# Attention and mixture of experts on one core: the last attention period in lists of its own, and the second batch's gate steps placed anew

## The edit

Six things are done.

- The last attention period gets lists of its own (`LAST`), one for each engine, with the order of attention units and of batch 0's stage-C steps written out. Its transposed scores use four banks instead of three (the fourth is `BK[3]`).
- Batch 1's steps are placed by `SECOND`, at other half experts than before, and the gate arithmetic is cut into seven steps instead of three.
- For batch 1, ScalarE computes the sums of squares (`Square` with `accum_out`), multiplies by the reciprocal root, and copies out the transposed gate rows; all three were VectorE's. For batch 0 VectorE keeps them, and takes over the copies `ot` and one of `h2h`.
- The two gates are computed from the difference of the two largest logits with `Tanh`, where before all logits went through `Exp`. A `Silu` on a dummy is issued before the last `o_copy`.
- The first gate row of chunk 0 is spread by a matmul into a PSUM bank (`ROW_0`) rather than written to DRAM and read back. TensorE waits for the gate rows only before its first up product.
- `gg` has four buffers instead of two. The residual sum x + y goes from VectorE to GpSimd, and the banks of gate and up products are swapped.

```diff
+LAST = {
+    "pe": """
+    p0.0 attn0 v10- v11- t1 p0.1 p1.0 attn1 wo0 p1.1 wo1 p2 p3 v0 p4.0 p4.1 v1 p5.0 p5.1 o1 v2 v3 p6.0
+    p6.1 htr0 v4 p7.0 htr1 v5 o0 p7.1 p8.0 logits p8.1 p9.0 v6 v7 p9.1 p10 v8 p11 v9 gtr0 gtr1 v10 v11
+    """.split(),
+    "act": """
+    x0.0 x0.1 v11- x0.2 x0.3 x1.0 x1.1 x1.2 x1.3 x2.0 x2.1 x3.0 x3.1 x4.0 x4.1 x4.2 x4.3 x5.0 x5.1 x5.2
+    x5.3 v3 x6.0 x6.1 x6.2 x6.3 h2t0 x7.0 x7.1 h2t1 x7.2 x7.3 x8.0 x8.1 x8.2 x8.3 x9.0 x9.1 tanh x9.2
+    x9.3 x10.0 x10.1 x11.0 x11.1
+    """.split(),
+    "dve": """
+    ot0 t1 ot1 sum0 stats0 sum1 stats1 mean norm0 norm1 o1 o0 h2h0 lo0 first equal lead rest second sums
+    gates h2h1 lo1 grow0 grow1
+    """.split(),
+}
+SECOND = {
+    "pe": {3: "attn0 attn1", 5: "wo0 wo1", 13: "htr0", 14: "htr1", 16: "logits", 26: "gtr0 gtr1"},
+    "act": {4: "ot0 ot1", 6: "square0", 7: "square1", 11: "norm0", 12: "norm1", 14: "h2t0 h2h0", 15: "h2t1",
+            16: "h2h1", 21: "tanh", 27: "grow0 grow1"},
+    "dve": {5: "sum0", 6: "sum1", 17: "first", 18: "equal", 19: "lead", 21: "rest", 22: "second", 23: "sums",
+            24: "gates", 26: "lo0", 28: "lo1"},
+}
+ROOT = 8
-        C_AT = {"act": ((2, 2, 13, 13, 14, 14, 16), (3, 4, 17, 18, 19, 20, 23)),
-                "dve": ((2, 2, 3, 3, 3, 4, 4, 6, 6, 7, 8, 8, 11, 11),
-                        (5, 6, 8, 9, 10, 14, 15, 19, 21, 22, 24, 25, 27, 28)),
-                "root": (3, 11),
-                "pe": ((0, 2, 2, 6, 6, 7, 11, 11), (2, 4, 5, 15, 16, 21, 26, 26))}
+NTB, NTB_LAST = 3, 4
+NGG = 4
-        A_BANKS, U_BANKS = (BK[0], BK[1]), (BK[4], BK[5])
+        A_BANKS, U_BANKS = (BK[4], BK[5]), (BK[0], BK[1])
+        ROW_0 = BK[3]
+        T_LAST = [tb[(NU * (NG - 1) + k) % NTB][:, :] for k in range(NTB)] + [BK[3]]
+            def c_square(c):   # ScalarE
...
+                        act.activation(h2[:, k, :], y[:, k, :], ACT.Square, scale=HID ** -0.5,
+                                       accum_out=rms[:, k:k + 1]).then_inc(c_sq, 1)
+            def c_norm(c):   # ScalarE
...
+                        last = act.activation(h2[:, k, :], y[:, k, :], ACT.Copy, scale=rms[:, k:k + 1])
-            def c_exp(b, X):
+            def c_tanh(b, X):
                 act.wait_ge(c_sh, b + 1)
-                act.activation(ex[:, :, :], lg[:, :, :], ACT.Exp).then_inc(c_ex, 1)
+                act.activation(half_t[:, :], lead[:, :], ACT.Tanh, scale=0.5).then_inc(c_ex, 1)
+            last_period(NG - 1)
+            act.activation(warm[:, :], warm[:, :], ACT.Silu)
             o_copy(NG - 1, 1)
@@ VectorE, chunk
-                    if m % 2 == 0:
-                        dve.wait_ge(ld_b[e % 4], 32 * ch + 16 * (e // 4 + 1))
+                    gates = wbc[e % 4][:, :]
+                    if first and e == 0:
+                        gates = ROW_0
+                        dve.wait_ge(d_row, 1)
+                    elif m % 2 == 0:
+                        dve.wait_ge(ld_b[e % 4], 32 * ch + 16 * (e // 4 + 1) - (16 if e % 4 == 0 else 0))
@@ TensorE, before and in chunk 0
-            pe.wait_ge(c_lo, 2)
-            pe.wait_ge(c_gc, 2)
+            pe.wait_ge(c_lo, 1)
+                        elif which:
+                            pe.wait_ge(c_gc, m + 1)
+                        if first and m == which == 0:
+                            pe.wait_ge(one_row, 2)
+                            pe.wait_ge(c_gc, 1)
+                            pe.matmul(ROW_0, row_0[:, :], gate_wt[0][:, 0:C2], start=True, stop=True).then_inc(d_row, 1)
```

More of the change, by code:

```diff
@@ L250, in build_program @@
         sw = [sb(f"sw{i}", [P, C2], F, s_c) for i in range(2)]
[L251 removed]
+        gg = [sb(f"gg{i}", [P, C2], F, s_c) for i in range(NGG)]
         gh = [sb(f"gh{i}", [P, C2], FR, s_c) for i in range(4)]
@@ L448, in chunk @@
             def chunk(ch, first=False):
-                for e in range(E):
-                    if not (first and e < 4):
+                for e in range(1 if first else 0, E):
+                    if not (first and e <= 4):
                         sp.wait_ge(d_sw, 2 * E * ch + 2 * (e - 4) + 2)
@@ L564, in period @@
                                            pattern=[[0, some], [1, P]], channel_multiplier=-1).then_inc(k_done, 1)
-                    if last and s == C_AT["root"][0]:
+                    if last and s == TC - 1:
                         c_root(0)
             def c_root(b):
+                r = rms[:, T * b:T * (b + 1)]
+                if b == 1:
+                    pool.wait_ge(c_sq, T)
+                    pool.tensor_scalar(r, r, EPS, None, ALU.add).then_inc(c_var, 1)
                 pool.wait_ge(c_var, b + 1)
-                r = rms[:, T * b:T * (b + 1)]
                 pool.tensor_tensor(r, r, m_half[:, :], ALU.pow).then_inc(c_rms, 1)
@@ L583, in chunk @@
                         pool.wait_ge(d_dn, 2 * E * ch + m - 3)
-                    pool.tensor_tensor(gl[m % 4][:, :], gg[m % 2][:, :], gh[m % 4][:, :].bitcast(F),
+                    pool.tensor_tensor(gl[m % 4][:, :], gg[m % NGG][:, :], gh[m % 4][:, :].bitcast(F),
                                        ALU.subtract).then_inc(d_lo, 1)
-                    if first and m == C_AT["root"][1]:
+                    if first and m == ROOT:
                         c_root(1)
+                    if m == E:
+                        pool.wait_ge(c_y, ch + 1)
+                        xs = x[:, bass.ds(TC * ch, TC), :].rearrange("p t d -> p (t d)")
+                        ys = y[:, bass.ds(TC * ch, TC), :].rearrange("p t d -> p (t d)")
+                        pool.tensor_tensor(xs, xs, ys, ALU.add).then_inc(d_x, 1)
             chunk(0, first=True)
@@ L719, in o_copy, with c_ot_copy, step @@
                 act.copy(o_sb[c][:, :], o_acc[:, :]).then_inc(o_cp, 1)
-            def c_ot(c):
+            def c_ot_copy(c):
                 def step(b, X):
                     act.wait_ge(c_tr, 4 * b + c + 1)
-                    act.copy(ot[b][:, C2 * c:C2 * (c + 1)], X[c]).then_inc(c_cp, 1)
+                    act.copy(ot[b][:, C2 * c:C2 * (c + 1)], X[c]).then_inc(c_ot, 1)
+                return step
+            def c_square(c):
+                def step(b, X):
+                    act.wait_ge(c_y, 2 * b + c + 1)
+                    for i in range(TC * c, TC * (c + 1)):
+                        k = T * b + i
+                        act.activation(h2[:, k, :], y[:, k, :], ACT.Square, scale=HID ** -0.5,
+                                       accum_out=rms[:, k:k + 1]).then_inc(c_sq, 1)
+                return step
+            def c_norm(c):
+                def step(b, X):
+                    act.wait_ge(c_rms, b + 1)
+                    for i in range(TC * c, TC * (c + 1)):
+                        k = T * b + i
+                        last = act.activation(h2[:, k, :], y[:, k, :], ACT.Copy, scale=rms[:, k:k + 1])
+                    last.then_inc(c_h, 1)
                 return step
@@ L755, in unit, with last_period, period @@
                 p0 = REP * s % NPB + heads[0]
-                src = tb[v % NTB][:, 0:w * len(heads)].rearrange("p (k n) -> p k n", k=len(heads))
+                src = t_bank(v)[:, 0:w * len(heads)].rearrange("p (k n) -> p k n", k=len(heads))
                 act.activation(pt[:, p0:p0 + 2 * len(heads) - 1:2, 0:w], src, ACT.Exp).then_inc(e_done, 1)
-            def period(n, last=False):
+            def last_period(n):
+                for word in LAST["act"]:
+                    if word in STEPS:
+                        STEPS[word](0, BANKS_C[0])
+                    elif word[0] == "x":
+                        s, k = word[1:].split(".")
+                        unit(n, int(s), int(k))
+                    else:
+                        kind, s, part, back = token(word)
+                        o_copy(n - back, 0 if s == TC - 1 else 1)
+            def period(n):
                 for item in work(n):
@@ L781, in _ @@
             head_start()
-            for n in range(NG):
-                period(n, last=n == NG - 1)
+            for n in range(NG - 1):
+                period(n)
+            last_period(NG - 1)
+            act.activation(warm[:, :], warm[:, :], ACT.Silu)
             o_copy(NG - 1, 1)
@@ L983, in c_link, with c_ot_copy, step, c_sum @@
                 dve.wait_ge(cv, c_steps[0])
-            def c_x2(c):
+            def c_ot_copy(c):
+                def step(b, X):
+                    dve.wait_ge(c_tr, 4 * b + c + 1)
+                    dve.tensor_copy(ot[b][:, C2 * c:C2 * (c + 1)], X[c]).then_inc(c_ot, 1)
+                return step
+            def c_sum(c):
                 def step(b, X):
@@ L990, in step, with c_h2h @@
                     ys = y[:, T * b + TC * c:T * b + TC * (c + 1), :].rearrange("p t d -> p (t d)")
-                    c_link(dve.tensor_tensor(ys, ys, X[c], ALU.add))
+                    dve.tensor_tensor(ys, ys, X[c], ALU.add).then_inc(c_y, 1)
+                return step
+            def c_h2h(c):
+                def step(b, X):
```

(89 more changed lines are left out.)

97 lines of the change are left out of this document (56 added, 41 removed).

## What the kernel has to compute

```python
# F(x): B = 2, S = 1024, 16 heads of 8, 4 key heads, E = 8 experts of 256, two per token
h = rmsnorm(x, ln1_w)
q, k, v = rope and split of h @ wqkv.T
x = x + softmax(causal(q @ k.T) * 8 ** -0.5) @ v @ wo
h = rmsnorm(x, ln2_w)
rprobs = softmax(h @ gate_w.T)
topw, topi = top_k(rprobs, 2)
topw = topw / sum(topw)
out = sum over e of ((silu(h @ w1[e].T) * (h @ w3[e].T)) @ w2[e].T) * wfull[:, e]
return x + out
```

## Where the time went without the edit

| | before |
|---|---|
| median of 3 runs | 476.51 us |
| profiled execution | 471.6 us, span 469.9 us |
| TensorE matmul busy | 428.0 us, 91% |
| VectorE busy | 357.9 us, 76% |
| ScalarE busy | 284.9 us, 61% |
| GpSimd busy | 191.1 us, 41% |
| chain that ended last | PE 63%, DVE 19%, issue 8%, ACT 6% |

### Its profile

How to read it: one execution, slowest core, us unless ns; L and a number is a source line. 1 busy time by engine, 2 the same in 40 slices (tenths; PEclk the granted TensorE clock), 3 DMA queues, 4 the chain that set the end, 5 groups by cost and what they waited for, 6 DMA issues and landing times.

```text
span 469.9 us, 8824 instructions
## 1 busy us (share of the span) xinstructions
PE 428.0 (91%) x3008; PEld 265.4 (56%) x3008; DVE 357.9 (76%) x607; ACT 284.9 (61%) x550; POOL 191.1 (41%) x339
## 2 busy tenths in 40 slices
PE   1987886999999999999999989979979969999995
PEld 1943553544455454545445445458768658888883
DVE  6693887879989898988989832546968867877873
ACT  2545351477979688777868668544536625555552
POOL 6001331015647373544032331334655425666663
PEclk9998757589999999999999997989989979999999
DMA  7814350001001020101000000061211205322210
GB/s 221 276 37 133 90 181 3 0 3 53 2 22 33 2 56 1 53 3 41 14 4 3 3 1 2 3 114 55 58 45 59 55 1 96 85 69 60 74 22 23
DMA packets 17127, 24.18 MB, mean 51 GB/s; under 512 B 2638, under 2 KB 7630, under 8 KB 17086
## 3 DMA queue, kind: packets, MB, share of 16 engines
q1 hardware_dynamic: 16126, 22.47, 17.8%
q0 software_dynamic: 960, 1.18, 1.0%
HBM read 18.34 MB, written 5.05 MB: 50 GB/s over the span
## 4 chain that ended last, share of the span: by engine, by line
PE 63%; DVE 19%; issue 8%; ACT 6%; DMA 2%; POOL 1%; POOLq 0%; DVEq 0%; ACTq 0%; SPq 0%
PE o_bank L1311 14%; PE tb L1294 11%; PE sp L1254 9%; PE sp L1425 6%; DVE mx L942 6%; PE tb L1425 6%; PE o_bank L1403 4%; DVE mx L940 3%; ACT pt L757 2%; PE o_bank L1406 2%; PE sp L1260 2%; PE sp L1274 2%; DVE sw L1106 2%; DVE gg L1113 1%; DVE stats L835 1%
## 5 line engine op out<-in xcount | busy, mean ns | idle before, releaser
L757 ACT ACTIVATE pt<-tb 128x512 f32<-128x512 f32 (+2 forms) x320 | 157.8, 562 | 65.4 <-PE tb L1294 63.2
L942 DVE TENSOR_REDUCE mx<-sp 128x2 f32<-128x1024 f32 (+1 forms) x128 | 143.0, 1155 | 18.0 <-PE sp L1260 9.9
L584 POOL TENSOR_TENSOR gl<-gg,gh 128x512 fp32r<-128x512 f32 x64 | 85.4, 1336 | 73.8 <-ACT gh L795 72.2
L1294 PE MATMUL tb<-q_stk,k_stk 64*128 64x512 f32 (+3 forms) x384 | 91.5, 423 | 3.3 <-ACT pt L757 2.9
L1254 PE MATMUL sp<-k_stk,q_stk 62*128 62x512 f32 (+3 forms) x384 | 85.6, 440 | 7.2 <-DVE mx L942 3.7
L1311 PE MATMUL o_bank<-pt,v_all 128*32 128x512 f32 (+3 forms) x768 | 81.8, 507 | 0.0
L562 POOL TENSOR_TENSOR tick<-tick 128x1 f32<-128x1 f32 x96 | 18.7, 195 | 153.2 <-ACT pt L757 153.1
L1294 PEld LDWEIGHTS tb<-q_stk,k_stk 64*128 64x128 f32 x384 | 45.7, 195 | 56.8 <-ACT pt L757 50.8
L1106 DVE TENSOR_TENSOR sw<-silu,wbc 128x512 f32<-128x512 f32 x64 | 53.0, 828 | 31.2 <-ACT silu L806 24.7
L806 ACT ACTIVATE silu<-sp 128x512 f32<-128x512 f32 x64 | 38.3, 599 | 54.6 <-PE sp L1425 54.2
L1254 PEld LDWEIGHTS sp<-k_stk,q_stk 62*128 62x128 f32 x384 | 42.7, 203 | 27.1 <-DVE mx L942 12.3
(11 more groups left out here) (198 smaller groups left out, 565.4 us busy)
## 6 DMA issues: line engine op xcount, KB each, us to landing
wbc<-g_scr SPq DMA_DIRECT2D x32, 256.0 KB, 3.4
w13r<-w_t SPq DMA_DIRECT2D x1, 2048.0 KB, 10.4
q_scr<-q_hi SPq DMA_DIRECT2D x8, 256.0 KB, 3.7
q_stk<-q_scr SPq DMA_DIRECT2D x20, 96.0 KB
x<-x_in SPq DMA_DIRECT2D x4, 256.0 KB, 3.9
q_scr<-q_lo SPq DMA_DIRECT2D x4, 256.0 KB, 4.2
result<-x SPq DMA_DIRECT2D x4, 256.0 KB, 2.3
k_stk<-k_scr SPq DMA_DIRECT2D x10, 96.0 KB
```

The costliest lines, as they stand in the source:

```text
L584: pool.tensor_tensor(gl[m % 4][:, :], gg[m % 2][:, :], gh[m % 4][:, :].bitcast(F), ALU.subtract).then_inc(d_lo, 1)
L757: act.activation(pt[:, p0:p0 + 2 * len(heads) - 1:2, 0:w], src, ACT.Exp).then_inc(e_done, 1)
L942: dve.reduce_max(half[:, :, t, i % TC], src[:, :, 0:w], AX.X).then_inc(s_free, 1)
L1294: last = pe.matmul(tb[(v + k) % NTB][:, w * x:w * (x + 1)], k_stk[n % NQ][rows_, P * j:P * (j + 1)], q_stk[n % NQ][rows_, c, h // 2, q0:C2 ...
```

## Expected

TensorE was taken to bound the experts, losing time only in a few waits. Gains of 8 us (waits), 4 us (lower clock) and 1.5 us (last period) sum to 13.5 us: 476.5 - 13.5 = 463 us, range 455 to 471 us.

## On the chip

New time over old: 0.952, so faster.

The kernel after takes 447.71 us, the median of 10 runs (445.95 to 450.1). Beside it the kernel before took 475.25 us (467.1 to 476.93, 10 runs). The ratio is 0.952, with a 95% interval of 0.947 to 0.957. The profiled executions are 471.6 and 447.71 us, their spans 469.9 and 446.0 us, so the two traces show a gain of 23.9 us.

What follows compares the result with a forecast made beforehand.

Steps and rivals of the forecast that it cites:

- the price of the last period: Last attention period: of TensorE's 2.6 us wait for exponentials that free the score banks, the fourth bank gives back 1.5 us.
- the term for the lower clock: Experts, behind three idle times: two or three groups of slow matmuls each, 0.58 us apiece, an estimated gain of 4 us.
- What bounds the kernel: Experts: TensorE bounds, losing 8.8 us to waits before gate transposes (4.6), normed-row transposes (2.4) and at chunk 0's start (1.8).
- The 8: Experts: 8 of the 8.8 us that TensorE waits for gates, norms and the first gate row are gained.
- The forecast's mechanism for this: Experts: steps move ahead of their readers, norms on ScalarE at half experts 11 and 12, gates done at 24.
- The table loads: ScalarE around the exponential for batch 1's gates: two loads, 1.28 us each, belong to the 4.6 us wait; nothing added.
- The first gate row: Start of chunk 0: VectorE waits for the row from DRAM, TensorE loses 1.8 us; a PSUM bank brings it sooner.
- The way to a slower kernel: Experts and last period: ScalarE's and VectorE's added work stalls TensorE anew, about 478 us; slower by over 1% has chance 0.04.

## Review

### Why the prediction was wrong: right direction, both large terms too small

The forecast was 463 us with a range of 455 to 471; measured were 447.7 us, a gain of 27.5 us between the medians and of 23.9 us between the two traces, where 13.5 us were forecast. The main causes are two. The fourth bank lets the paired matmuls of the last attention period run side by side (3.9 to 5.4 us of this period's gain of 5.8 at full clock, by estimate), and the second batch's steps no longer stop TensorE in the experts (10.7 of their 15.8 us). The step that failed is the price of the last period, 1.5 us where 7.4 came; the term for the lower clock was too small as well.

- **What bounds the kernel** was right. TensorE bounds the experts, and what it lost there were waits for the second batch's norms (2.4 us) and gates (4.6 us) and for the first products (1.8 us). Matmuls at the lower clock stood behind the first two. Behind the third the clock stayed at 1.00; the lower clock came there behind a further wait of 0.9 us, for a step of VectorE that the same gate row had held up, which the forecast didn't count. In the trace after, the waits for norms and gates are gone, the one for products is 1.0 us, and three expert matmuls take 0.70 us where they took 1.28.
- **The last attention period** was put at 1.5 us, part of the 2.6 us that TensorE waited there for exponentials. It gave 7.4 us (41.1 to 33.7 us). This is the step that failed: only the idle time was counted. TensorE's idle time in the period fell by 2.9 us and its busy time by 4.5. The matmuls of the transposed scores take half the rows of the array each and run in pairs side by side when both have a bank. With three banks the second of a pair often waits and then runs alone, which a profile counts as busy. Sixty of them were busy 14.8 us before and 10.2 us after, 14.1 us with the fourth bank alone taken out of the kernel after, and 12.4 us with it alone put into the kernel before. With the bank alone taken out the period took 42.5 us and the kernel 458.2 us, 0.971 of the kernel before beside it; with it alone put in, 37.2 us and 465.7 us, 0.984. At full clock, by estimate, the bank gave 3.9 us in the old order and 5.4 in the new, and all else that was changed in this period, the orders written out in lists above all, 0.4 us without the bank and 1.9 us with it.
- **The experts** were put at 12 us, 8 of waits and 4 of lower clock; they gave 15.8 us (162.8 to 147.0). The 8 came out, in part by luck: TensorE's idle time fell by 8.0 us, 7.8 of it at the three waits named, 0.9 at the one not counted, less 0.7 for new ones. The term of 4 us is the one mis-sized here, as TensorE's busy time fell by 7.8. The mean clock rose from 0.96 to 0.99, by an estimate from the lengths of three windows and their clocks worth 6 us instead of 4. Dense matmuls also start 0.228 us apart instead of 0.234 (an estimate of 3.6 us), which nothing in the forecast has, and the matmul that spreads the gate row costs 1.1 us; the three come to 8.5 us, a little over what was measured, as two of them are estimates. The main cause is the second batch's steps: with their old places and the work on VectorE put back together the stage took 157.7 us, 10.7 us of the 15.8, the waits of 3.3 us for gates and 2.2 us for norms came back, and the mean clock of the 45 us around them fell from 1.00 to 0.90. The forecast's mechanism for this held, but it named the earlier places first. The places alone put back cost 4.3 us, the work alone 2.8 us, both 10.7: ScalarE's norms come in time at the old places too, and VectorE's come in time at the new ones. For the norms either half hides the other's loss; the gates' wait of 3.3 us came back with the places alone too, and not with the work alone.
- **The table loads** were told to belong to the gates' wait and given nothing. The Tanh came without any: with the old places and the old division of work but Tanh instead of Exp, the wait for the gates was 3.3 us instead of 4.6. No run separates the loads from the rewritten gate arithmetic, but the trace of before bounds them. VectorE, whose gates TensorE waited for, lost 0.68 us to the silu that stood behind the loads, and had no other idle time from there until the gates were done. So the loads account for at most 0.7 of the 4.6 us; the rest of the difference stays open. The Trainium skill, "ScalarE: Activation LUTs", section "What ACT_TABLE_LOAD costs", gives 1283 ns for the load, as the trace has it, and about 2.66 us for each switch with a drain. Here the ScalarE instruction ahead of the first load ended at 368.09 us, the load began at 368.10, and the exponential at 369.40: a switch took 1.3 us, and the measurement decides.
- **The first gate row** was counted with 1.8 us of wait and some lower clock. Put back through DRAM alone it cost 1.5 us in the trace, and in the times it can't be told from nothing. VectorE waited 5.05 us for it, as before (4.94). No lower clock stood behind.
- **The way to a slower kernel**, ScalarE's added work and VectorE's added copies making TensorE wait in new places, did not come: the largest new wait is 1.3 us in two parts, for GpSimd's low parts. (Its two waits of 5 us with 2 us behind each come to 14 us and so to 477 us, not 478.)

Of the experts' 15.8 us some 3.6 us (162.8 - 157.7 - 1.5) are not reached by undoing the places, the work and the gate row. That is what the distance of dense matmuls is worth by the estimate above. It is 0.234 us in the two kernels with the old program for the experts (before, and before with the fourth bank) and 0.228 us in the six with the new one, those with old places, old work, both, and the row through DRAM among them. So none of these brings it. What is left are the swapped banks of gate and up products, the four buffers of products and the new memory addresses that come with them, the sum on GpSimd, Tanh with the rewritten gate arithmetic, and the `Silu` on a dummy, which moved a table load from 305.09 us to 294.57 us, ahead of the experts. None of them was tried alone, and the cause stays open.

Single traces carry noise of this size. The last period, with the same instructions, took 33.7 to 33.8 us at a mean clock of 0.95 in four kernels and 32.5 us at 1.00 in a fifth. With the fourth bank alone put into the kernel before, the experts, whose program was the same, took 160.9 us instead of 162.8, and the stretch ahead of the last period 3.5 us more. So shares of 2 us or less in either stage, the 1.5 us of the gate row above all, are within what a single trace can say, and the 2.8 us of the work alone is not far from it.

### What to carry to other kernels

Busy time of TensorE is not work done: where small matmuls are meant to run in pairs, compare the busy time of their line per matmul with that of a stretch without waits before pricing a missing bank by its idle time alone. A step that TensorE waits for in a dense stretch costs its wait and often more. Behind each wait for norms or gates here that was looked at (2.2 to 4.6 us) stood 3.4 to 5.4 us at the lower clock, by estimate a loss of half of that; behind a wait of 2.6 us at the experts' start stood none. So it pays to bring it ahead in either way, an earlier place or a less loaded engine. When two remedies act on the same wait, undoing each alone can understate both; undo them together once. And before a rest is called noise or put down to small changes, compare the distance of dense matmuls at the same clock in the two traces.

### What the runs showed of the hardware that was not expected

- Two matmuls of 64 rows into different PSUM banks start at the same instant and end together: both at 270.58 us for 0.50 us. The second alone, behind a wait for its bank, takes 0.44 to 0.50 us again at the upper clock.
- Tanh between two Silu needed no table load (0.20 us for 128 x 8), while Exp in the same place was between two loads of 1.28 us each.
- A 2.24 us idle time of TensorE was followed by 3.4 us at the lower clock, dense matmuls 0.43 us apart instead of 0.23. With the gate row through DRAM one of 2.61 us was followed by none (granted clock 1.00 from 296 to 308 us). But the clock also fell without any idle time: in the last period of the kernel after TensorE was idle for 0.05 us in all, and its mean clock was 0.95.
- A square with a row sum on ScalarE, 128 x 128, takes 0.31 us and a second record of 0.19 us that reads the sum; with overlap a group of four took 1.3 us, as long as four plain multiplications by a row scale.
- The same dense matmuls of 512 columns, at the upper clock, start 0.234 us apart in one program and 0.228 us in another, over some 300 neighbours in each of eight traces; matmuls of the attention scores took the same in both (58.0 us busy from 100 to 260 us). What sets the distance is open.
